# A fused transformer layer on one core: an older tile's work moved inside the last attention pair, one low part and one output tile placed elsewhere

## Chip, core and metric

The kernel runs on one core of one Trainium2 chip. The metric is device time in microseconds, from launch to the last result in memory. Three runs of the kernel before gave 302.24, 303.06 and 301.3 us, median 302.24 us.

## What is computed

Images of 8 samples are cut into 64 patches each and projected to 256 channels; 77 text rows are put behind them, so there are 8 x 141 = 1128 rows of 256. Then comes an attention block without a softmax over positions, and a mixture of 8 experts, of which each row takes two, plus a shared expert. Cut to what matters:

```python
h = concat([tok(x), txt], axis=1)                      # 8 x 141 x 256
# attention on a = layernorm(h), 16 heads of 16
q = softplus(gelu(a @ q_w1.T + q_b1) @ q_w2.T + q_b2)  # k alike
v, g = gelu(a @ v_w.T + v_b), gelu(a @ g_w.T + g_b)
z = 1.0 / (einsum('bhcn,bhc->bhn', q, k.sum(-1)) * SCALE + 256)
A = einsum('bhcn,bhcm->bhnm', q, k)
out = (einsum('bhnm,bhdm->bhdn', A, v) * SCALE + v) * z
h = h + (out.reshape(b, n, 256) * g) @ p_w.T + p_b
# feed-forward on f = layernorm(h)
w = softmax of the two best of f @ Wg                  # 2 of 8 experts
y = sum_e w[e] * (silu(f @ W1[e]) * (f @ W2[e])) @ W3[e]
h = h + y + (silu(f @ Ws1) * (f @ Ws2)) @ Ws3
```

## The kernel before

Every engine has an instruction list of its own, written out by hand, and waits on semaphores by hand. Products of fp32 operands are made from a high and a low part (names ending in h and l), in three passes; the low part is the value less the high part and is made by VectorE (DVE) or GpSimd (POOL).

The attention runs over TI = 4 pairs of samples (gp = 0 to 3). For each pair TensorE does gram(gp) (q times k), sums (matmuls of one column, behind DVE's masked), spread (the inverse denominators over a bank, behind DVE's inverses) and mixed(gp) (the product with v, behind DVE's scaled). mixed raises at_o once for the first sample with the odd rows and once for the second. DVE then does gate_mix, SyncE (SP) stores the result to mix_dram (mix_out), and loads it back as 128-row tiles xs (load_rows, semaphore ld_xs), since the rows of a sample and the rows of a tile don't match. There are TF = 9 tiles, grouped in twos (GROUPS). mix_turn(k) on TensorE transposes the tiles of group k, ScalarE copies them (mix_copy), project(k) multiplies by p_w, and DVE's stream(k) adds this to the rows hb and takes their statistics. In pairs 0 to 2 TensorE has the second layer of q and k for the next pair (layer2) between these steps; in pair 3 it has none, as nxt is empty. Group 2 is turned and projected behind the loop, ahead of nine spins. A spin is a product of the identity with itself into a column range that nobody reads. The spins are followed by mix_turn(3), three spins, turn2(0), turn2(1) (transposes of the normalized rows x2), project(3) and so on, up to shared_up(0), which begins the shared expert.

On ScalarE (ACT) shared_high(0) makes the high part of the shared weights, into ws12h. That tile lies where mm3 lies, which mixed reads.

The expert slots: the rows are sorted by expert and worked in SLOTS = 25 slots of 128 rows. Per slot s TensorE does x_turn, up (two products, semaphores sl_a and sl_b), h_turn and down. DVE does x_low(s), h_prod(s) (after ScalarE's silu) and h_low(s). Before the first slots DVE has still to make low parts of the expert weights: low12(e) of W1 and W2, low3(e) of W3, counted by we_l, and shared_add(i), which adds the shared expert's output of tile i to hb when TensorE's shared_down(i) has released it (s_dn). The first four tiles are done before the slots, tiles 4 to 8 behind them.

The tail: when the last slot is scattered to y_dram, its rows are loaded back as tiles yb, two halves per row. For tiles below ON_PE DVE adds both halves to hb (combine(i), two adds). For tiles in ON_PE TensorE adds the halves to the shared expert's sum in its own bank (pair_sum), and one DVE add, shared_add(i, o_r), finishes the tile. SP stores each tile on o_r.

Of the kernel before, what the change touches and what calls it, by code (L numbers as in the profile page):

```python
# [13 lines left out]
B, CH, IMG = 8, 3, 128  # L14
# [12 lines left out]
E = 8  # L27
# [10 lines left out]
UT = B + UR  # L38
# [3 lines left out]
TI = B // 2  # L42
# [4 lines left out]
TF = -(-T // P)  # L47
# [11 lines left out]
def fused_layer(nc, x, txt, Wp, tok_b, q_w1, q_b1, q_w2, q_b2, k_w1, k_b1, k_w2, k_b2, v_w, v_b,  # L59
# [11 lines left out]
    with ExitStack() as ctx:  # L71
# [290 lines left out]
        POOL12 = (0, 1, 2)  # L362
        EARLY = 2 * (TI - 1)
        DOWN = (6, 7, 2, 3, 4, 5, 6, 0, 1)
        ON_PE = (TF - 2, TF - 1)
        BEFORE_SLOTS = 4
        FIRST3 = 4

# [247 lines left out]
        def _(act):  # L616
# [121 lines left out]

            act.wait_ge(ld_ws, 16 * 5)
            act.wait_ge(ws_z, 2)  # L740
            act.wait_ge(at_m3, B)
            shared_high(0)
            deviations(0, EARLY)
            act.wait_ge(ld_we, 16 * 2 * E)
            act.wait_ge(at_g, 3 * TI)
            high12(0)
            act.wait_ge(at_o, 2 * TI)
            act.wait_ge(mix_out[B - 2], 32)
            act.wait_ge(mix_out[B - 1], 32)
            shared_high(1)  # L750
# [83 lines left out]
        def _(dve):  # L834
# [229 lines left out]
            def low12(e):  # L1064

                dve.wait_ge(we_h, e + 1)
                dve.tensor_tensor(w12l[:, e, :, :], w12[:, e, :, :], w12h[:, e, :, :], ALU.subtract).then_inc(we_l, 1)
# [121 lines left out]
            def x_low(s, j):  # L1189
                dve.wait_ge(sl_xh, s + 1)  # L1190
                dve.tensor_tensor(sl_xTl[:, j, :].rearrange("p (k c) -> p k c", k=KC), ps[:, 4 * j:4 * j + 2, 384:512],
                                  sl_xTh[:, j, :].rearrange("p (k c) -> p k c", k=KC), ALU.subtract).then_inc(sl_xl, 1)

            def shared_add(i, done=s_o):
                n = rows_of(i)
                dve.wait_ge(s_dn, i + 1)
                dve.tensor_tensor(hb[0:n, i, :], ps[0:n, DOWN[i], 0:C], hb[0:n, i, :], ALU.add).then_inc(done, 1)
# [9 lines left out]
            for e in range(2, FIRST3):  # L1207
                low3(e)
            x_low(0, 0)
            shared_add(3)  # L1210
            for e in range(FIRST3, E - 1):
                low3(e)
            x_low(1, 1)

            def h_low(s, j):
                dve.wait_ge(sl_hh, s + 1)
# [2 lines left out]
            def h_prod(s, j):  # L1219
                dve.wait_ge(sl_si, s + 1)  # L1220
                dve.wait_ge(sl_b, s + 1)
                dve.tensor_tensor(sl_h[:, j, :], sl_s[:, j, :], ps[:, 4 * j + 1, 0:H], ALU.mult).then_inc(sl_hr, 1)  # L1222
# [4 lines left out]
                h_prod(s + 1, 1 - j)  # L1227

            h_prod(0, 0)
            low12(E - 1)  # L1230
            dve_body(0, 0)
            low3(E - 1)
# [28 lines left out]
        def _(pe):  # L1261
            pe.wait_ge(k_ready, CONSTS)

            def spin(n, bank):

                for _ in range(n):
                    pe.matmul(ps[:, bank, C:C + P], ident[:, :], ident[:, :], start=True, stop=True)
# [107 lines left out]
            def layer2(v):  # L1375
                if v >= 2:
                    pe.wait_ge(sp_y, v - 1)
                for n, (src, w) in enumerate((((q1Th, q1Tl), QW2), ((k1Th, k1Tl), KW2))):
                    ins = token_major(ps[:, 4 + v % 2, n * C:(n + 1) * C], src, *SOFT[v], w)
                ins.then_inc(sp, 1)  # L1380
# [115 lines left out]
            for gp in range(TI):  # L1496
                nxt = SOFT_OF[gp + 1] if gp + 1 < TI else ()
                gram(gp)
                for v in nxt[0:1]:
                    layer2(v)  # L1500
                sums(2 * gp)
                sums(2 * gp + 1)
                for v in nxt[1:2]:
                    layer2(v)
                spread(2 * gp)
                spread(2 * gp + 1)
                for v in nxt[2:]:
                    layer2(v)
                if gp >= 1 and nxt:
                    mix_turn(gp - 1)  # L1510
                mixed(gp)
                if gp >= 1 and nxt:
                    project(gp - 1)


# [13 lines left out]
                                            start=(k + a == 0), stop=(k == KC - 1 and a == 2))  # L1529
                ins.then_inc(s_up, 1)  # L1530

            pe.wait_ge(sp_y, UT)
            mix_turn(TI - 2)
            project(TI - 2)
            spin(9, 5)
            mix_turn(TI - 1)
            spin(3, 5)
# [194 lines left out]
```

## Time and profile before

| | |
|---|---|
| median of three runs | 302.24 us (301.3 to 303.06) |
| the profiled execution | 302.33 us, of which the span is 300.6 us |
| mean granted TensorE clock | 0.983 |
| TensorE (PE) busy | 275.3 us, 92% of the span |
| VectorE (DVE) busy | 164.4 us, 55% |
| ScalarE (ACT) busy | 129.3 us, 43% |
| GpSimd (POOL) busy | 85.4 us, 28% |
| chain that ended last | PE 77%, DVE 9%, SP's queue 6%, DMA 4% |

Times count from the start of the span, in us. A row of a timeline gives start, duration, engine, line, operation, what it writes and reads, the count, and in brackets the idle time ahead of it and what ended it. In the chain of waits each row is start, duration and what ran. A fp32 product of TensorE shows as two records, so nine spins are 18 rows. Ends of matmuls are modelled. PEclk is the granted clock in tenths in the page's slices of 7.5 us, and as a fraction of 2.4 GHz elsewhere. mm2 and mm3 show as mm, xn2 as xn, W1/W2 and W3 as w.

### The profile page before, as it was taken

The numbers are of one execution on the slowest core, as the hardware profiler recorded it, in microseconds if no ns is written. First come the engines' busy times: TensorE is split into PE (matmuls) and PEld (weight loads), VectorE is DVE, ScalarE is ACT, GpSimd is POOL, SyncE is SP. The second block draws the span as 40 slices with busy tenths as digits, with TensorE's granted clock in tenths as the row PEclk, the third lists the DMA queues.
The fourth block names the chain that finished last, engine by engine and source line by source line (L and its number), as shares of the span: only waits on it lengthen the run. The fifth ranks groups of instructions, "written<-read, shape, count | busy, mean of one in ns | idle before, by whom it ended". The sixth has DMA issues, their size and how long they took to land.

```text
span 300.6 us, 5496 instructions
## 1 busy us (share of the span) xinstructions
PE 275.3 (92%) x1801; PEld 252.6 (84%) x1802; DVE 164.4 (55%) x399; ACT 129.3 (43%) x241; POOL 85.4 (28%) x105
## 2 busy tenths in 40 slices
PE   2858989999999979789999999799999999999996
PEld 2856878899888877689999987699999999999864
DVE  0045688547678753984365989853333333334244
ACT  2113456469835504862262296244444444444100
POOL 9501200070000200039000023245555555553300
PEclk9979999999999977999999999999999999999999
DMA  6986216991044554795000001112111121100086
GB/s 186 188 216 223 66 26 199 376 394 53 0 58 56 181 107 68 229 332 170 2 0 0 3 4 32 38 58 79 57 61 58 59 73 48 35 21 2 0 270 194
DMA packets 42441, 31.72 MB, mean 106 GB/s; under 512 B 21498, under 2 KB 39932, under 8 KB 42406
## 3 DMA queue, kind: packets, MB, share of 16 engines
q1 hardware_dynamic: 38046, 23.43, 27.0%
q0 software_dynamic: 2800, 5.42, 6.2%
q10 hardware_dynamic: 1576, 2.62, 3.1%
q8 instruction: 12, 0.20, 0.3%
q14 instruction: 7, 0.06, 0.1%
HBM read 24.96 MB, written 9.05 MB: 113 GB/s over the span
## 4 chain that ended last, share of the span: by engine, by line
PE 77%; DVE 9%; SPq 6%; DMA 4%; issue 2%; ACT 2%; DVEq 0%
PE ps L1626 15%; PE ps L1528 10%; PE ps L1644 9%; PE ps L1607 9%; PE ps L1371 7%; PE ps L1362 7%; SPq L447 5%; DMA wnat<-in_L_attn_p_w_dram 4%; PE ps L1634 3%; PE ps L1464 2%; PE ps L1591 2%; PE ps L1327 2%; PE ps L1390 1%; PE ps L1579 1%; PE ps L1406 1%
## 5 line engine op out<-in xcount | busy, mean ns | idle before, releaser
L597 POOL DMA_INDIRECT sl_x<-xn_dram,idx x25 | 27.2, 1089 | 52.3 <-issue 42.8
L610 POOL DMA_INDIRECT y_dram<-sl_y,idx x25 | 25.6, 1025 | 37.6 <-ACT sl_y L804 29.4
L1626 PE MATMUL ps<-w12h,sl_xTh 128*128 x100 | 34.4, 344 | 0.0
L1217 DVE TENSOR_TENSOR sl_hTl<-ps,sl_hTh 128x384 fp32r<-128x384 f32 x25 | 13.9, 557 | 36.0 <-ACT sl_hTh L798 36.0
L1626 PE MATMUL ps<-w12h,sl_xTl 128*128 x100 | 32.2, 322 | 0.0
L1626 PE MATMUL ps<-w12l,sl_xTh 128*128 x100 | 32.2, 322 | 0.0
L804 ACT ACTIVATE sl_y<-ps,gate 128x256 f32<-128x256 f32 x25 | 11.9, 475 | 42.3 <-PE ps L1644 42.3
L1607 PE MATMUL ps<-ws,hsT 128*128 128x256 f32 (+3 forms) x108 | 26.9, 393 | 0.0
L1528 PE MATMUL ps<-x2Th,ws12h 128*128 128x384 f32 (+1 forms) x72 | 24.7, 343 | 1.0 <-DVE hsT L1061 0.8
L1607 PEld LDWEIGHTS ps<-ws,hsT 128*128 128x128 f32 (+3 forms) x108 | 18.7, 187 | 7.0 <-issue 5.0
L1528 PE MATMUL ps<-x2Tl,ws12h 128*128 128x384 f32 (+1 forms) x72 | 23.9, 332 | 0.0
L1528 PE MATMUL ps<-x2Th,ws12l 128*128 128x384 f32 (+1 forms) x72 | 23.9, 332 | 0.0
L1222 DVE TENSOR_TENSOR sl_h<-sl_s,ps 128x352 f32<-128x352 f32 x25 | 13.0, 521 | 16.2 <-PE ps L1626 16.2
L1644 PE MATMUL ps<-w3h,sl_hTh 128*128 x75 | 21.2, 283 | 0.0
L1644 PE MATMUL ps<-w3l,sl_hTh 128*128 x75 | 21.2, 283 | 0.0
L1644 PE MATMUL ps<-w3h,sl_hTl 128*128 x75 | 21.2, 283 | 0.0
L728 ACT ACTIVATE sil<-ps 128x384 f32<-128x384 f32 (+3 forms) x18 | 8.7, 484 | 26.4 <-PE ps L1528 26.4
L1626 PEld LDWEIGHTS ps<-w12h,sl_xTh 128*128 128x128 f32 x100 | 18.8, 188 | 0.3 <-issue 0.3
L1626 PEld LDWEIGHTS ps<-w12l,sl_xTh 128*128 128x128 f32 x100 | 18.9, 189 | 0.0
L1626 PEld LDWEIGHTS ps<-w12h,sl_xTl 128*128 128x128 f32 x100 | 18.8, 188 | 0.0
L588 POOL TENSOR_TENSOR w12l<-w,w12h 128x1408 fp32r<-128x1408 f32 x3 | 9.6, 3232 | 29.6 <-DVE xn L994 29.6
L794 ACT ACTIVATE sl_s<-ps 128x352 f32<-128x352 f32 x25 | 11.6, 466 | 11.1 <-PE ps L1626 11.1
(240 smaller groups left out, 697.2 us busy)
## 6 DMA issues: line engine op xcount, KB each, us to landing
w<-in_L_ffn_W_dram SPq DMA_DIRECT2D x16, 352.0 KB, 8.2
w<-in_L_ffn_W_dram SPq DMA_DIRECT2D x8, 256.0 KB, 3.5
xn_dram<-xn SPq DMA_DIRECT2D x2, 768.0 KB
ws<-in_L_ffn_Ws_dram SPq DMA_DIRECT2D x2, 704.0 KB, 4.7
hb<-h_dram SPq DMA_DIRECT2D x1, 1024.0 KB
mix_dram<-og SPq DMA_DIRECT2D x8, 128.0 KB
xs<-mix_dram SPq DMA_DIRECT2D x8, 128.0 KB, 2.0
yb<-y_dram SPq DMA_DIRECT2D x4, 256.0 KB, 5.1
```

The lines of the kernel that those rows point to most:

```text
L447: sp_.dma_start(wnat[:, n, :, :], w.rearrange("(k p) c -> p k c", p=P)).then_inc(ld_wn, 16)
L597: pool.indirect_dma_start(out=sl_x[:, s % 2, :], out_offset=None, in_=xn_dram, in_offset=bass.IndirectOffsetOnAxis(ap=idx[:, s:s + 1], axi ...
L610: pool.indirect_dma_start(out=y_dram, out_offset=bass.IndirectOffsetOnAxis(ap=idx[:, s:s + 1], axis=0), in_=sl_y[:, s % 2, :], in_offset=N ...
L804: act.activation(sl_y[:, j, :], ps[:, 4 * j + 3, 0:C], ACT.Copy, scale=gate[:, bass.ds(s, 1)]).then_inc(sl_yr, 1)
L1217: dve.tensor_tensor(sl_hTl[:, j, :], ps[:, 4 * j + 2, 0:KH * P], sl_hTh[:, j, :], ALU.subtract).then_inc(sl_hl, 1)
L1222: dve.tensor_tensor(sl_h[:, j, :], sl_s[:, j, :], ps[:, 4 * j + 1, 0:H], ALU.mult).then_inc(sl_hr, 1)
L1362: ins = pe.matmul(by_batch(ps[:, 4 + n % 4, :], c), lhs, rhs, start=(k + a == 0), stop=(k == KC - 1 and a == 2))
L1371: ins = pe.matmul(out, unit(lhs, k, kind, n), rhs, start=(k + a == 0), stop=(k == KC - 1 and a == 2))
L1528: ins = pe.matmul(ps[:, PAIR[v % 2] + n, 0:rows_in(cs)], lhs[:, n, k, ms], rhs[:, k, cs], start=(k + a == 0), stop=(k == KC - 1 and a == 2))
L1607: ins = pe.matmul(ps[0:n, DOWN[i], 0:C], hsT[0:r, c, k, c0:c0 + n], ws3[0:r, k, :], start=(k == 0), stop=(k == KS - 1 and i not in ON_PE))
L1626: ins = pe.matmul(ps[:, 4 * j + n, 0:H], x[:, j, k * P:(k + 1) * P], w[:, at12], start=(k == 0 and w is w12hf and x is sl_xTh), stop=(k == ...
L1644: ins = pe.matmul(ps[:, 4 * j + 3, 0:C], h[:, j, k * P:(k + 1) * P], w[:, at3], start=(k == 0 and w is w3hf and h is sl_hTh), stop=(k == K ...
```

## The change

ON_PE is (8,) for (7, 8): tile 7 is finished by combine on DVE, and its shared_add stands with those of tiles 4 to 6 in front of all combines. ScalarE's shared_high(0) waits for at_o (all of mixed) in place of at_m3. DVE does x_low(1,1) straight behind x_low(0,0), and low3(6) behind h_prod(0,0). TensorE in pair 3 does four spins ahead of sums and three ahead of spread, then mix_turn(2) ahead of mixed(3) and project(2) behind it; those two are gone from behind the loop.

```diff
-        ON_PE = (TF - 2, TF - 1)
+        ON_PE = (TF - 1,)
@@ scalar
-            act.wait_ge(at_m3, B)
+            act.wait_ge(at_o, 2 * TI)
             shared_high(0)
             deviations(0, EARLY)
             act.wait_ge(ld_we, 16 * 2 * E)
             act.wait_ge(at_g, 3 * TI)
             high12(0)
-            act.wait_ge(at_o, 2 * TI)
@@ vector
             x_low(0, 0)
+            x_low(1, 1)
             shared_add(3)
-            for e in range(FIRST3, E - 1):
+            for e in range(FIRST3, E - 2):
                 low3(e)
-            x_low(1, 1)
...
             h_prod(0, 0)
+            low3(E - 2)
             low12(E - 1)
             dve_body(0, 0)
             low3(E - 1)
@@ tensor
                 gram(gp)
                 for v in nxt[0:1]:
                     layer2(v)
+                if not nxt:
+                    pe.wait_ge(sp_y, UT)
+                    spin(4, 5)
                 sums(2 * gp)
                 sums(2 * gp + 1)
                 for v in nxt[1:2]:
                     layer2(v)
+                if not nxt:
+                    spin(3, 5)
                 spread(2 * gp)
                 spread(2 * gp + 1)
                 for v in nxt[2:]:
                     layer2(v)
-                if gp >= 1 and nxt:
+                if gp >= 1:
                     mix_turn(gp - 1)
                 mixed(gp)
-                if gp >= 1 and nxt:
+                if gp >= 1:
                     project(gp - 1)
...
-            pe.wait_ge(sp_y, UT)
-            mix_turn(TI - 2)
-            project(TI - 2)
             spin(9, 5)
             mix_turn(TI - 1)
             spin(3, 5)
```

## Rows read from the trace of the kernel before

**Rows 1.** The page's slices: granted clock of TensorE in tenths

```profile
PEclk9979999999999977999999999999999999999999
```

**Rows 2.** Chain of waits behind the last slot: start, us, what

```profile
296.00 1.94 PE ps L1691 x8
...
297.97 0.43 DVE hb L1197
```

**Rows 3.** Timeline of DVE behind the last slot

```profile
287.13 0.42 DVE L1197 TENSOR_TENSOR hb<-ps,hb 128x256 f32<-128x256 f32 x1 [2.56 <-PE ps L1607]
...
290.12 0.42 DVE L1197 TENSOR_TENSOR hb<-ps,hb 128x256 f32<-128x256 f32 x1 [2.56 <-PE ps L1607]
290.46 5.65 DVE L1246 TENSOR_TENSOR hb<-hb,yb 128x256 f32<-128x256 f32 x14
297.10 0.42 DVE L1197 TENSOR_TENSOR hb<-ps,hb 128x256 f32<-128x256 f32 x1 [1.00 <-PE ps L1691]
```

**Rows 4.** Tile yb, loads of the scattered rows, issued 286.0 to 288.0

```profile
DMA to landing us min/median/max: 3.5/5.2/7.8
```

**Rows 5.** Timeline of TensorE and DVE around slots 0 and 1

```profile
189.07 2.68 DVE L1071 TENSOR_TENSOR w3l<-w,w3h 128x768 fp32r<-128x768 f32 x3
...
190.50 0.32 PE L1626 MATMUL ps<-w12h,sl_xTl 128*128 x1
...
192.01 0.51 DVE L1222 TENSOR_TENSOR sl_h<-sl_s,ps 128x352 f32<-128x352 f32 x1
192.44 1.62 DVE L1067 TENSOR_TENSOR w12l<-w,w12h 128x1408 fp32r<-128x1408 f32 x1
...
193.97 0.55 DVE L1217 TENSOR_TENSOR sl_hTl<-ps,sl_hTh 128x384 fp32r<-128x384 f32 x1
...
195.09 0.28 PE L1644 MATMUL ps<-w3h,sl_hTh 128*128 x1
```

**Rows 6.** Timeline behind the last pair: spins, stream(2), mix_turn(3), x2_low(0)

```profile
119.19 2.17 PE L1267 MATMUL ps<-ident 128*128 128x128 f32 x18
119.39 0.76 DVE L978 TENSOR_TENSOR hb<-ps,hb 128x256 f32<-128x256 f32 x2 [2.89 <-PE ps L1464]
...
123.35 0.44 PE L1449 MATMUL ps<-ident,xs 128*128 128x128 f32 x2 [1.77 <-DMA xs<-mix_dram]
...
125.23 0.75 DVE L1040 TENSOR_TENSOR x2Tl<-ps,x2Th 128x256 fp32r<-128x256 f32 x2
```

**Rows 7.** Timeline of TensorE in pair 3: sums, spread, mixed, mix_turn(2)

```profile
108.62 0.61 PE L1406 MATMUL ps<-ones,mm 128*128 128x1 f32 x4 [0.97 <-DVE mm L936]
...
110.86 2.08 PE L1414 MATMUL ps<-ident,zr 128*128 128x128 f32 x8 [0.46 <-DVE zr L946]
...
112.73 1.16 PE L1427 MATMUL ps<-mm,vT 128*128 128x128 f32 x4
...
113.81 1.07 PE L1436 MATMUL ps<-mm,vT 128*32 128x128 f32 x8
...
115.83 0.85 PE L1449 MATMUL ps<-ident,xs 128*128 128x128 f32 x4
```

**Rows 8.** Windows: length, busy per engine (count), PEclk, DMA share, GB/s

```profile
107.00:109.50 2.50, 1.34 (x14) 1.07 (x13) 2.36 (x9) 0.00 (x0) 0.00 (x0) 1.00 0.39 43
...
112.70:116.00 3.30, 3.30 (x19) 2.63 (x18) 1.28 (x3) 0.00 (x0) 0.00 (x0) 0.50 0.13 38
...
121.50:123.30 1.80, 0.08 (x1) 0.00 (x0) 1.76 (x7) 1.80 (x2) 0.00 (x0) 1.00 0.68 198
```

**Rows 9.** Load of tile 5: SP's timeline, and the answer on tile xs

```profile
111.70 0.33 SPq L421 DMA_DIRECT2D xs<-mix_dram  x1
...
DMA to landing us min/median/max: 2.0/2.0/2.0
```

**Rows 10.** Timeline of TensorE in pair 2: the same steps of mixed

```profile
102.07 0.68 PE L1427 MATMUL ps<-mm,vT 128*128 128x128 f32 x4
102.69 0.63 PE L1436 MATMUL ps<-mm,vT 128*32 128x128 f32 x8
```

## Prediction

> **What bounds the kernel now.** I read the page first, then the chain of waits around the three places that the diff touches, then the timeline of each engine there. In the page's slices TensorE is the busy engine nearly everywhere, and its granted clock shows one dent in the middle of the kernel [rows 1]. The three places are the last attention pair (103 to 130 us), the start of the expert slots (187 to 197 us) and the tail behind the last slot (282 us to the end). In between the chain runs through TensorE with a fixed period per slot, so what the first two places gain or lose arrives at the end one for one.
>
> The profiled execution took 302.33 us: a span of 300.6 us and 1.73 us around it. The median of the three runs is 302.24 us, so the sum below is made on 302.33 and stands 0.1 us above the median.
>
> **Part 1, the tail (ON_PE).** Today TensorE sums tiles 7 and 8 of the routed results itself (pair_sum). Its eight matmuls of 1.94 us end at 297.94, and one DVE add of 0.43 us follows [rows 2]. DVE meanwhile adds the shared part of tile 6 at 290.12, then does 14 combine adds for tiles 0 to 6 in 5.65 us, 0.404 us from one to the next, and is then idle for 1.00 us [rows 3]. With ON_PE = (8,) the loop of shared adds ahead of the combines runs over tiles 4 to 7, not 4 to 6. So DVE, which works in order, waits for shared_down(7) before its first combine. TensorE's tiles are 2.99 us apart, by the adds behind them (tile 5 at 287.13 and tile 6 at 290.12 [rows 3]). Tile 7 is then due at 290.12 + 2.99 = 293.1. From there: the shared add (0.35 until the next starts), 16 combine adds x 0.404 = 6.46, and the shared add of tile 8 (0.43): 293.10 + 0.35 + 6.46 + 0.43 = 300.34. Today that last add ends at 297.97 + 0.43 = 298.40 [rows 2]; the last store follows it at once. **Cost: +1.95 us.** TensorE's saving (four of the eight matmuls, about 1.0 us) is worth nothing, since it starts them at 296.00 [rows 2] and would end at 297.0, long before DVE. The loads of the y rows hide: they land at most 7.8 us after their issue from 286.0 on [rows 4], so the tail is set by DVE alone. Bounds: if the stores, now closer together (0.8 us apart, the last two 0.45), queue up, 2.25; if tile 7's down projection comes 0.25 earlier than tile 6's did, 1.7. Tile 7's two adds that leave TensorE take 0.81 us of the 1.95; the rest is that the 14 others start late.
>
> The row has one add end 0.42 us after its start, but the next starts after 0.404. The Trainium skill (VectorE: DVE Perf Modes, The TRN2 errata) gives an fp32 tensor_tensor of N elements (N + 151)/0.96 ns, which is 424 ns for N = 256. As a spacing this would make the estimate of the 16 adds 6.78 us and the cost 2.27 us; no term here uses it.
>
> **Part 2, slot 0 (low3(6) and x_low(1,1)).** Today DVE does three low3 of 0.89 us each from 189.07, then x_low(1,1), and only then h_prod(0,0) at 192.01. Its inputs are ready with the last matmul of up(0), at 190.50 + 0.32 = 190.82 [rows 5]. After the change x_low(1,1) (0.4 us) lies in the pause ahead of shared_add(3), in which DVE waits for TensorE's shared_down(3) in any case and which I take to hold it (if it doesn't, at most 0.4 is lost); two low3 end at about 190.86, and h_prod starts at about 190.9, 1.1 us earlier. The second term comes behind it. DVE then does low3(6) (0.87 from start to start) and low12(7) (1.53) before h_low(0,0), which started at 193.97 and took 0.55 [rows 5]. It moves by -1.1 + 0.87 = -0.23 only and ends at 194.29. up(1) on TensorE ends 1.1 us earlier, at about 194.0, so down(0), whose first matmul stood at 195.09 [rows 5], now waits for h_low: it starts at about 194.29 + 0.15. **Gain: 0.65 us.** Bounds: 0.2 (if more than this waits behind h_low) and 1.1 (if h_low doesn't end last). The next steps have room: x_low(2) and h_prod(1) on DVE end at about 195.1, and down(0) at 195.5.
>
> **Part 3, the last attention pair.** Three edits act together.
>
> *Fillers.* One spin costs 2.17 / 9 = 0.24 us [rows 6]. Four take 0.97 and fill the 0.97 us ahead of sums(6), where TensorE waits for DVE [rows 7]. Three take 0.72 and lie in the pause of 0.46 ahead of spread(6) [rows 7]. So they cost between 0 and 0.3 us. What they buy is clock. Between 107.0 and 109.5 TensorE was busy 1.34 of 2.50 us, much of it with matmuls of one column; behind that the granted clock is 0.50 (1.2 GHz) and stays there in 112.7 to 116 [rows 8]. Later a stretch of 2.17 us of spins is followed by 1.80 us with TensorE idle, and the clock stays at 1.00 (2.4 GHz) [rows 6, 8]. The changed kernel looks like the latter, so I take it that the clock stays up.
>
> *The moved mix_turn(2).* It now stands ahead of mixed(3), and it waits for the loads of tiles 4 and 5 from mix_dram. The load of tile 5 is issued at 111.70 and lands 2.0 us later, at 113.70 [rows 9]. Nothing ahead of it moves, since it hangs on pair 2. Today mixed(3) starts at 112.73 and mix_turn(2) only at 115.83, when the load is long there [rows 7]. Queued behind the new wait on TensorE is the whole of mixed(3), and behind that the gating, the stores to mix_dram, and the loads of tiles 6 and 7. With two transposes (0.3 us) after the landing mixed(3) starts at 114.0, 1.27 us later than today. Its first release (rows and the first batch) came 113.81 + 1.07 - 112.73 = 2.15 us after its start at the low clock [rows 7]; the same step of pair 2 at the high clock took 102.69 + 0.63 - 102.07 = 1.25 [rows 10]. So the fillers give 0.90 back: the release stands at 115.25 for 114.88, +0.37. I take +0.3 for the loads of tiles 6 to 8 and mix_turn(3), which stood at 123.35 [rows 6].
>
> *The moved project(2).* It now follows mixed(3) at once, from 114.0 + 1.9 (mixed(3) whole at the high clock) to about 117.8, and so stream(2) on DVE, which began at 119.39, begins 1.5 us earlier [rows 6]. That chain ran through DVE to x2_low(0) at 125.23 [rows 6]. But x2_low(0) also needs turn2(0), which TensorE does behind mix_turn(3) and three spins: 123.35 + 0.44 + 0.72 + 0.3 for its transposes + 0.35 for ScalarE's copy = 125.2, no slack against 125.23. So the DVE chain leads by 1.5 us, then waits, and the load takes its place as the bound. ScalarE's new wait (at_o for at_m3) holds shared_high(0), and queued behind it deviations(0) and high12(0), until mixed(3) ends at about 115.9. I cost it at nothing: shared_high(0) takes 1.5 us and is done by 117.4, and deviations(0) waits for stream(2), at 119.4, in any case. Without that cover each us of delay there would be a us for DVE's normed(0). **Sum of part 3: +0.2 us**, between -0.3 and +1.4.
>
> On TensorE's order a rule bears: the Trainium skill (TensorE: Matmul & The Clock Gate, Part 3: Packing small matmuls) says matmuls start and end strictly in program order. By it mixed(3) can't pass the waiting transposes; if it could, the time would be that of the third case below.
>
> **Sum.** +1.95 - 0.65 + 0.2 = +1.5 us on 302.33: 303.8 us.
>
> **Rivals.** *The clock falls all the same* (during the pause from about 111.7 to 113.7, in which TensorE has two transposes only). Then mixed(3) starts at 114.15 and its release comes 2.15 later, at 116.3, +1.4 on today; project(2) is slow too. Part 3 costs 1.3, and the time is 302.33 + 1.95 - 0.65 + 1.3 = 304.9. For it speaks that the pause is of the same kind as the one ahead of today's fall. *The pause goes away, and the kernel isn't slower:* the load of tile 5 lands by 112.1, before TensorE is through with spread(7). Then mixed(3) starts at about 112.4 at the high clock, and its release comes at 113.6, 1.3 us earlier; the DVE chain, 1.5 us earlier, lets this through. The sum is +1.95 - 0.65 - 1.3 = 0.0: 302.3. It decides once the landing is 1.6 us earlier than 113.70, against which stands that nothing ahead of it is touched. *The tail's price isn't paid:* if DVE were ready for tile 8 as today, the time would be 302.33 - 0.65 + 0.2 = 301.9. The program order of DVE speaks against it.
>
> **Chances.** Forecast 0.55, clock falls 0.27, early load 0.08, no price in the tail 0.05, something else 0.05. A measurement of this kernel can tell about 0.5% (1.5 us) from no change. The forecast lies just at that bound (303.75), so it goes to slower a little more than half; the second case goes there wholly: slower 0.60, same 0.34, faster 0.06. The range reaches from the early load to the case of the fallen clock with 0.3 us for the stores: 302.4 to 305.2.
>
> **What would show it.** In the changed profile: one DVE shared add at about 293 and 16 combines behind it without a pause, TensorE idle at the end; a pause of TensorE before mix_turn(2) that ends with the load of tile 5, and the clock of that stretch; h_prod(0,0) about 1.1 us and down(0) about 0.65 us closer to the end of up(0). I am wrong if the combines begin before shared_down(7), or if the wait for tile 5 is short.

## The result, and the profile after

The changed kernel is slower than the kernel before. Six runs gave a median of 306.93 us (305.98 to 310.19) against 302.99 us (301.3 to 303.53) for six of before: a ratio of 1.0154, with a 95% interval of 1.0102 to 1.0206. The forecast was 303.8 us, +0.5%; the range ended at 305.2. The sign was there, and the term of the tail, but the loss is about three times as large (0.0154 of 302.99 is 4.7 us, for +1.5). The profiled execution took 306.43 us, with a span of 304.7 us. In the ratios of this document a run more than 1.5% above the fastest of its kernel is left out, and since the clock fell in some of these runs and not in others, the ratios of e4_attn_22 (four of twelve left out), e8_attn_28 (three) and e5_fill (two) are low: over all their runs the medians lie 1.07%, 0.95% and 0.31% above that of before.

The three places of the prediction, in the order of time. First the chain of waits through and behind the last pair (start, us, what), which answers to [rows 6, 7 and 9]:

```profile
113.87 0.44 PE ps L1449 x2
...
117.56 4.08 DMA mix_dram<-ogr
...
122.10 2.28 DMA xs<-mix_dram
...
124.42 0.69 PE ps L1449 x2
125.11 1.28 PE ps L1267 x6
126.39 0.85 PE ps L1474 x4
127.25 2.81 PE ps L1464 x8
```

TensorE waits for tile 5 until 113.87, as forecast (113.70), and the wait for tile 7 now ends at 124.42 and not at 123.35 [rows 6]. The chain lies on the transfers there, no longer on project(2) and DVE, as it did before (chain of waits of before):

```profile
119.39 0.76 DVE hb L978 x2
...
121.62 2.03 DVE xn L994 x6
```

From mix_turn(3) to the first product of shared_up(0) it takes 124.42 to 132.28, that is 7.86 us; before it was 123.35 to 129.75, 6.40 us.

TensorE's timeline in pair 3, which answers to [rows 7]:

```profile
107.43 1.16 PE L1267 MATMUL ps<-ident 128*128 128x128 f32 x8
108.47 0.61 PE L1406 MATMUL ps<-ones,mm 128*128 128x1 f32 x4
...
109.74 0.91 PE L1267 MATMUL ps<-ident 128*128 128x128 f32 x6
110.49 1.06 PE L1414 MATMUL ps<-ident,zr 128*128 128x128 f32 x8
...
113.87 0.44 PE L1449 MATMUL ps<-ident,xs 128*128 128x128 f32 x2 [0.89 <-DMA xs<-mix_dram]
114.14 0.61 PE L1427 MATMUL ps<-mm,vT 128*128 128x128 f32 x4
114.68 0.63 PE L1436 MATMUL ps<-mm,vT 128*32 128x128 f32 x8
```

The spins fill the pauses, spread takes 1.06 us for 2.08, and mixed(3) runs at the high clock from 114.14. Windows of one us (length, busy per engine, granted clock, DMA share, GB/s) show where the clock did fall:

```profile
112.00:113.00 1.00, 0.44 (x2) 0.20 (x2) 0.00 (x1) 0.00 (x0) 0.00 (x0) 1.00 0.10 29
...
120.00:121.00 1.00, 0.00 (x0) 0.00 (x0) 1.00 (x4) 0.95 (x1) 0.00 (x0) 1.00 0.53 133
121.00:122.00 1.00, 0.15 (x1) 0.16 (x2) 1.00 (x5) 0.28 (x1) 0.00 (x0) 1.00 0.01 3
122.00:123.00 1.00, 0.28 (x2) 0.04 (x1) 1.00 (x1) 1.00 (x1) 0.00 (x0) 0.74 0.02 8
123.00:124.00 1.00, 0.00 (x0) 0.00 (x0) 0.64 (x1) 0.21 (x1) 0.00 (x0) 0.50 0.76 227
```

Not in the pause at 112, where the prediction's first rival had it, but in the next one. (The moment differs between executions: in the profile of e8_attn_28, with the same steps up to here, the clock is low from 114.3 to 117.7 us, right behind the first pause.) With mix_turn(2) and project(2) gone from there, TensorE has nothing but two transposes from 119.7 to 124.4 us. The clock falls to 0.50 (1.2 GHz) within that pause, and the row of project(3) then reads 2.81 us.

DVE at slots 0 and 1, which answers to [rows 5]:

```profile
191.25 0.42 DVE L1196 TENSOR_TENSOR hb<-ps,hb 128x256 f32<-128x256 f32 x1 [0.55 <-PE ps L1609]
191.59 1.82 DVE L1070 TENSOR_TENSOR w3l<-w,w3h 128x768 fp32r<-128x768 f32 x2
193.44 0.52 DVE L1221 TENSOR_TENSOR sl_h<-sl_s,ps 128x352 f32<-128x352 f32 x1
193.88 0.95 DVE L1070 TENSOR_TENSOR w3l<-w,w3h 128x768 fp32r<-128x768 f32 x1
194.75 1.62 DVE L1066 TENSOR_TENSOR w12l<-w,w12h 128x1408 fp32r<-128x1408 f32 x1
196.28 0.55 DVE L1216 TENSOR_TENSOR sl_hTl<-ps,sl_hTh 128x384 fp32r<-128x384 f32 x1
```

And the tail on DVE, which answers to [rows 3]:

```profile
292.25 0.42 DVE L1196 TENSOR_TENSOR hb<-ps,hb 128x256 f32<-128x256 f32 x1 [2.56 <-PE ps L1609]
295.24 0.42 DVE L1196 TENSOR_TENSOR hb<-ps,hb 128x256 f32<-128x256 f32 x1 [2.56 <-PE ps L1609]
295.58 6.43 DVE L1246 TENSOR_TENSOR hb<-hb,yb 128x256 f32<-128x256 f32 x16
301.93 0.42 DVE L1196 TENSOR_TENSOR hb<-ps,hb 104x256 f32<-104x256 f32 x1
```

Sixteen combine adds without a pause, behind tile 7's shared add, as the prediction drew it.

Where the 4.1 us between the two profiled spans lie: shared_up(0) starts 2.53 us later (132.28 for 129.75). That still stands at the last shared add ahead of the slots, 191.25 for 188.73. At the first one behind the slots it is 2.14 (286.29 for 284.15), so the slots gave 0.38 back. The last add ends at 302.35 for 298.40, 3.95 later, so the tail took 1.81. The last 0.15 is the last store.

### The profile page after: what moved, and what is told of

It is laid out like the page before. It is cut to its first block, busy times and chain, and to the rows that moved or that the text cites. A ratio compares the mean times of both kernels' runs of the same rounds, so it can differ in the third digit from the quotient of the medians.

```text
span 304.7 us, 5519 instructions
## 1 busy us (share of the span) xinstructions
PE 276.1 (91%) x1811; PEld 252.4 (83%) x1812; DVE 165.2 (54%) x401; ACT 129.7 (43%) x241; POOL 86.1 (28%) x105
## 4 chain that ended last, share of the span: by engine, by line
PE 72%; DVE 8%; SPq 7%; DMA 7%; issue 3%; ACT 2%; DVEq 0%
PE ps L1628 15%; PE ps L1533 10%; PE ps L1646 9%; PE ps L1609 8%; PE ps L1371 7%; PE ps L1362 7%; SPq L447 5%; DMA wnat<-in_L_attn_p_w_dram 4%; PE ps L1636 3%; DMA mix_dram<-ogr 2%; PE ps L1464 2%; PE ps L1593 2%; PE ps L1327 2%; DMA xs<-mix_dram 1%; DVE hb L1246 1%
## 5 line engine op out<-in xcount | busy, mean ns | idle before, releaser
L597 POOL DMA_INDIRECT sl_x<-xn_dram,idx x25 | 27.9, 1117 | 51.0 <-issue 42.5
```

The source lines that it names most:

```text
L597: pool.indirect_dma_start(out=sl_x[:, s % 2, :], out_offset=None, in_=xn_dram, in_offset=bass.IndirectOffsetOnAxis(ap=idx[:, s:s + 1], axi ...
```

## The experiments

A ratio is to the kernel before, run beside it on the same chip, with its 95% interval. The kernel before had medians of 300.5 to 301.2 us there, and its single runs spread over 299 to 304 us; the clock falls at other moments in each execution. So what is under about 1 us is read from inside the profiles (distances from a common point, one execution for each kernel), and ratios carry the verdicts. Two kernels that weren't run side by side are compared by their ratios to before.

### One part at a time

e1_tail:

```diff
-        ON_PE = (TF - 2, TF - 1)
+        ON_PE = (TF - 1,)
```

> The kernel before with ON_PE = (8,) alone. My sum priced this at +1.95 us: DVE starts its combines behind shared_down(7), does 16 of them in about 6.45 us without a pause, and ends on the shared add of tile 8. Theory (the tail carries half of the loss): +1.9 to +2.0 us, about +0.65%, behind the last slot, nothing ahead of it. Rival (the tail was hidden and the loss lies all in the attention pair): under +0.5 us.

Ratio 1.0073 (1.0045 to 1.0101), +2.2 us. The tail costs what the sum said, and the rival falls. In its profile the first shared add behind the slots starts at 286.91 and the last add ends at 302.98, 16.07 us for 14.25 before.

e2_slot:

```diff
             x_low(0, 0)
+            x_low(1, 1)
             shared_add(3)
-            for e in range(FIRST3, E - 1):
+            for e in range(FIRST3, E - 2):
                 low3(e)
-            x_low(1, 1)
...
             h_prod(0, 0)
+            low3(E - 2)
             low12(E - 1)
```

> The kernel before with the order of x_low(1,1) and low3(6) on DVE alone changed. Theory: h_prod(0,0) starts 1.1 us closer to the end of up(0), down(0) 0.5 to 0.65 us closer, and of that 0.4 to 0.65 us is left at the end of the slots: -0.2%. Rival (the later low parts give it back in slots 1 and 2): 0.0 us.

Ratio 1.0003 (0.9976 to 1.0030): the timing can't tell 0.4 us from nothing. Its profile has 95.08 us from the last shared add ahead of the slots to the first one behind them (188.58 to 283.66), where before has 95.42: 0.34 us less. That agrees with the 0.38 of the changed kernel. But in five later kernels with the slot part and a shift of TensorE's code (e12, e13, e15, e17, e18) this distance is 95.33, 95.74, 95.30, 95.36 and 95.34. The three that differ from another kernel by the slot part and little else gain 0.08 to 0.15 us on it (e12 on e11, e15 on e14, e18 on e16: 95.47, 95.38 and 95.46). So the gain is not a fixed one.

e3_attn: the spins of pair 3, the moved mix_turn(2) and project(2), and ScalarE's wait, nothing else.

```diff
-            act.wait_ge(at_m3, B)
+            act.wait_ge(at_o, 2 * TI)
             shared_high(0)
...
-            act.wait_ge(at_o, 2 * TI)
...
+                if not nxt:
+                    pe.wait_ge(sp_y, UT)
+                    spin(4, 5)
                 sums(2 * gp)
...
+                if not nxt:
+                    spin(3, 5)
                 spread(2 * gp)
...
-                if gp >= 1 and nxt:
+                if gp >= 1:
                     mix_turn(gp - 1)
                 mixed(gp)
-                if gp >= 1 and nxt:
+                if gp >= 1:
                     project(gp - 1)
...
-            pe.wait_ge(sp_y, UT)
-            mix_turn(TI - 2)
-            project(TI - 2)
             spin(9, 5)
```

> The kernel before with the edits of the last attention pair alone (seven spins, mix_turn(2) and project(2) moved, ScalarE's wait). The trace of the changed kernel shows TensorE without work from 119.7 to 124.4 us and a low clock from 122.7 to 129.2. Theory (the moved work had kept TensorE busy ahead of mix_turn(3); without it the clock falls, and the path from mix_turn(3) to shared_up(0) runs at the low clock): +2.0 to +2.9 us at shared_up(0). Rival (what costs is the late load of tile 7 alone, which follows the late mixed(3)): +0.4 to +1.1 us.

Ratio 1.0121 (1.0084 to 1.0158), +3.6 us. The part that the sum had at +0.2 us is the larger half of the loss. It is more than even the theory's upper end, so something beside the clock is in it. Its profile says where: from the first store of pair 2 to shared_up(0) it takes 28.39 us for 25.08. Of the 3.31 us, 0.65 lie ahead of the first store of pair 3 (the late mixed(3)), 1.44 between this store and mix_turn(3), and 1.22 behind that, at the low clock.

e6_move: e3_attn without the seven spins.

```diff
-                if not nxt:
-                    pe.wait_ge(sp_y, UT)
-                    spin(4, 5)
...
-                if not nxt:
-                    spin(3, 5)
```

> The kernel before with mix_turn(2) and project(2) moved (and ScalarE's wait) and no new spins in pair 3. Theory: TensorE's pause between spread(7) and the landing of tile 5 lies in front of mixed(3), which then runs at the low clock; the release comes 1.4 us later than before, and the clock has not risen or falls again ahead of mix_turn(3): +2.5 to +5 us on before, more than e3_attn. Rival (the spins do the harm in e3_attn): under +1 us.

Ratio 1.0131 (1.0081 to 1.0181), inside the theory's 2.5 to 5 us, though not clearly more than e3_attn. In its profile the first store of pair 3 is issued 12.36 us behind the first store of pair 2 (117.01 against 104.65). Before it is 10.71 (115.38 against 104.67), with the spins in the changed kernel 11.29 (115.81 against 104.52). So the move alone makes mixed(3) 1.65 us late, and the spins take that down to 0.58. The forecast for the release was +1.4 and +0.37.

### The clock ahead of mix_turn(3)

e4_attn_22 is e3_attn with more spins in the long pause:

```diff
-            spin(9, 5)
+            spin(22, 5)
```

> The kernel of e3_attn with 22 spins for the 9 ahead of mix_turn(3), about 3.1 us more of them, which end before tile 7 lands. Theory (clock): the clock stays at 1.00 behind mix_turn(3), the stretch from its last transposes to shared_up(0) goes back from 8.1 to about 6.4 us, and the kernel gets 1.5 to 1.9 us faster than e3_attn. Rival (the late load is all): same as e3_attn within 0.3 us.

Ratio 1.0052 (1.0015 to 1.0090), 1.0121 without them. The medians are nearer: 304.14 and 304.62 us, and the twelve runs lie between 300.52 and 306.45. So the gain over e3_attn is not clear of the noise. In its profile the spins ended at 122.8, TensorE paused for 1.77 us, and the clock fell at 125.9, in the middle of the stretch. A profile doesn't decide here, so the pause was filled wholly.

e8_attn_28:

```diff
-            spin(9, 5)
+            spin(28, 5)
```

> e3_attn with 28 spins for the 9, so that TensorE is busy until about 124.3 us, when tile 7 lands. In e4_attn_22 the clock still fell in the pause of 1.77 us that was left. Theory (clock): it stays at 1.00 up to shared_up(0), and the kernel is 1.5 to 2 us faster than e3_attn, that is +0.8 to +1.8 us on before, the late load being what is left. Rival (the late load is all, and the clock costs nothing): +3 to +3.6 us on before, as e3_attn.

Ratio 1.0078 (1.0038 to 1.0119), +2.3 us (+2.9 by the median of all twelve runs): between the two expectations. Its profile shows both sides (TensorE's timeline):

```profile
118.42 6.41 PE L1266 MATMUL ps<-ident 128*128 128x128 f32 x56
124.67 0.60 PE L1448 MATMUL ps<-ident,xs 128*128 128x128 f32 x4
...
126.21 1.89 PE L1463 MATMUL ps<-pwT,xsT 128*128 128x256 f32 x8
...
131.14 0.41 PE L1532 MATMUL ps<-x2Th,ws12h 128*128 128x384 f32 x1 [0.21 <-DVE x2Tl L1039]
```

The clock is 1.00 from 119 us on, project(3) takes 1.89 us, and mix_turn(3) to shared_up(0) takes 131.14 - 124.67 = 6.47 us, against 7.62 in e3_attn (125.38 to 133.00) and 6.40 before. So the low clock costs 1.15 us of that stretch in e3_attn (7.62 - 6.47) and 1.46 in the changed kernel (7.86 - 6.40). But 28 spins are too many: there is no pause ahead of mix_turn(3) at all, and it is late by itself.

### The spins without the move

e5_fill is the kernel before with the seven spins alone (the two edits of e3_attn that add spins). e5_fill_14 has also:

```diff
-            spin(9, 5)
+            spin(14, 5)
```

> The kernel before with the seven spins of pair 3 alone; mix_turn(2) and project(2) stay behind mixed(3). Theory (the spins hold the clock, the moved steps do the harm): mixed(3) runs at 2.4 GHz and starts about 0.8 us earlier, its first release comes 1.6 us earlier, and the kernel is 0.5 to 1.6 us faster than before, the less the more often the clock falls in the longer pause ahead of mix_turn(3). Rival (the spins themselves cost, or hold nothing): same as before or slower.

> e5_fill with 14 spins for the 9 ahead of mix_turn(3), 1.2 us more, which end before tile 7 lands. Theory: the pause of TensorE ahead of mix_turn(3) is as long as in the kernel before, the clock stays up behind it, and this is the fastest of the kernels: 1.0 to 1.6 us faster than before. Rival (the clock behind mix_turn(3) isn't what counts): same as e5_fill.

Ratios 1.0018 (0.9986 to 1.0050) and 1.0015 (0.9984 to 1.0047). Both missed. In the profile of e5_fill_14 the first half of the theory holds: the first store of pair 3 is issued at 112.83, 8.92 us behind that of pair 2, for 10.71 before. But mix_turn(3)'s second tile comes at 121.88, 17.97 us behind the first store of pair 2, for 18.68. Of 1.8 us gained, 1.1 are lost between the store and the load. The rest is lost to the clock. The second half of the theory didn't hold in this execution (TensorE's timeline, and the window of 121 to 122):

```profile
121.88 0.69 PE L1449 MATMUL ps<-ident,xs 128*128 128x128 f32 x2 [2.29 <-DMA xs<-mix_dram]
```

```profile
121.00:122.00 1.00, 0.12 (x1) 0.12 (x2) 1.00 (x1) 0.00 (x0) 0.00 (x0) 0.78 0.83 177
```

The pause was 2.29 us for 1.77 before, the clock fell in it, and from there to shared_up(0) it took 7.47 us for 6.40. For the 1.1 us behind the store, SyncE's timelines show where; first before, then e3_attn:

```profile
115.84 0.81 SPq L488 DMA_DIRECT2D mix_dram<-ogr  x1
...
117.13 0.95 SPq L488 DMA_DIRECT2D mix_dram<-ogr  x1
...
120.74 0.33 SPq L421 DMA_DIRECT2D xs<-mix_dram  x1
```

```profile
116.44 2.52 SPq L488 DMA_DIRECT2D mix_dram<-ogr  x1
...
119.42 0.91 SPq L488 DMA_DIRECT2D mix_dram<-ogr  x1
```

One issue takes 2.52 us for 0.81, and everything behind it is 1.7 us later. The same is seen in e4_attn_22 (1.95), e5_fill (2.50), e5_fill_14 (2.40) and e8_attn_28 (2.29), and in none of before, e1_tail, e2_slot and e6_move. What the five share is a row in the DMA view beside the stores, here of e3_attn, 117 to 118:

```profile
q1 hardware_dynamic: 1661, 0.11, 89.9%
q8 instruction: 1, 0.02, 6.0%
```

A single packet of the instruction queue of 16 KB takes 6% of one us on 16 engines, that is one engine for 1 us, in the middle of the 64-byte pieces of the stores. In the four kernels without the long issue the packet comes at 124.6 us or later. In the changed kernel it comes at 118.7, just behind the issues, which take 0.81 and 0.92; there the stretch from the last issue to the load of tile 7 is longer by 0.93 us (122.10 - 117.56 = 4.54 for 120.74 - 117.13 = 3.61). That it is TensorE's code is an inference from this: it moves when TensorE has more instructions. It isn't set by the number of instructions ahead alone, though: the packet in pair 2 comes at 105.5 in e3_attn and at 101.6 in e4_attn_22, which differ only in spins behind it. The next runs test it.

### Moving the packet

Products that nobody reads, at TensorE's very start, shift its later code. In e9_before_early, on the kernel before:

```diff
+            for _ in range(12):
+                pe.matmul(ps[:, TI - 1, C:C + 1], ident[:, :], ident[:, 0:1], start=True, stop=True)
+
             pe.wait_ge(ld_wp, 16)
```

> A control: the kernel before with 12 more products of the identity with one column at TensorE's very start. They compute nothing that is used; they push every later instruction of TensorE back by 48 places in its code. In the trace of before the 16 KB packets of the instruction queue come at 105.3 and 127.7 us, clear of the stores of the last pair (115.4 to 118.8). Theory: same as before within 0.3 us. If the extra instructions cost by themselves, it is slower.

Ratio 1.0033 (1.0003 to 1.0063), +1.0 us. The control missed, and in the telling way: the packet moved from 128.1 to 117.6 us, into the stores, and one issue is long in this kernel too (SyncE's timeline; the packet's row in the DMA view of 117 to 118 reads as in e3_attn):

```profile
115.44 0.81 SPq L488 DMA_DIRECT2D mix_dram<-ogr  x1
...
116.72 2.35 SPq L488 DMA_DIRECT2D mix_dram<-ogr  x1
```

The shift does more than this, so the +1.0 us is not the price of one packet. From the first store of pair 2 to shared_up(0) this profile has 26.19 us for 25.08: 0.60 less up to the first store of pair 3 (a packet left the stores of pair 2 as well, from 105.7 to 97.2 us), 0.94 more from there to mix_turn(3), and 0.77 more behind it, where the clock fell at 124.3.

e10_attn_early is e3_attn with the same edit, and e11_fill_early is e5_fill_14 with it:

> e3_attn with the same 12 small products at the start. In all profiles with the seven spins a 16 KB packet of the instruction queue (about 1 us on one DMA engine) falls into 114.8 to 118.7 us, among the stores of the last pair, and SyncE's issue of one store of the odd rows takes 1.9 to 2.5 us there for 0.8 to 0.95; in the four profiles without the spins neither is seen. Theory (the packet holds up the stores that are spread over the same engines): with TensorE's code shifted by 48 places the packet comes about 2 us earlier, before the stores, the issues take 0.8 to 0.95, and the kernel is 1.0 to 1.7 us faster than e3_attn (+2 to +2.5 us on before). Rival (packet and stall have another common cause, such as the clock): as e3_attn, +3.6 us.

> e5_fill_14 with the same 12 small products. In its profile the first store of pair 3 was issued 2.55 us earlier than in before, and a store issue of 2.40 us gave most of it back. Theory (packet): the long issue is gone, mix_turn(3) comes about 1.5 us earlier, and the kernel is 1 to 2 us faster than before. Rival: as e5_fill_14, +0.4 us on before.

e10_attn_early: 1.0034 (1.0003 to 1.0065), where e3_attn had 1.0121. That is 2.6 us back, more than the theory's 1.0 to 1.7, for an edit that only adds work. The packet is at 113.5 us, while no other transfer runs (DMA view of 113 to 114), and the issues are short:

```profile
q8 instruction: 1, 0.02, 8.8%
```

```profile
114.71 0.82 SPq L488 DMA_DIRECT2D mix_dram<-ogr  x1
...
116.00 0.92 SPq L488 DMA_DIRECT2D mix_dram<-ogr  x1
```

More than the packet of pair 3 is in the 2.6 us. The packet that before and e3_attn have in the stores of pair 2 (at 105.7 and 105.5 us) moved too, and the issue there takes 1.53 us for 2.94, so tile 5 lands sooner behind pair 2. By the profiles of e10 and e3_attn the first store of pair 3 comes 1.28 us closer to that of pair 2, mix_turn(3) 1.60 closer to the first store of pair 3, and shared_up(0) 0.27 closer to mix_turn(3). So the packet of pair 3 is about half of what is gained there.

e11_fill_early: 1.0005 (0.9970 to 1.0040), a miss. The packet moved to 113.5 us, but here the stores begin at 113.14, and one issue still takes 1.81 us. And the clock fell at 123.1.

All profiles together give the clearest sight of the packet. From the issue of the last store of pair 3 to that of the load of tile 7, 15 of them take 3.56 to 3.67 us. The five others are the changed kernel, with the packet just behind the issues (4.54), and the four in which the last issue itself is a long one (4.74 to 5.09: e5_fill, e5_fill_14, e8 and e9). And where the packet began ahead of the first issue of 64-byte pieces, that issue is the longer, the more of the packet reaches into it: nothing or 0.11 us in e18 and e17 (0.81 us), 0.25 and 0.28 in e10 and e16 (0.82 and 0.85), 0.41 in e13 (1.00), 0.65 in e12 (1.23), 1.24 in e11 (1.81).

e12_fill_slot_early is e11_fill_early with the slot part:

> e11_fill_early and the slot part of the change. Theory: the two gains add up; the slot part gave 0.34 us between the last shared add ahead of the slots and the first one behind them in its own profile: 0.3 to 0.4 us faster than e11_fill_early. Rival: no difference.

0.9987 (0.9952 to 1.0022). The difference of 0.2% is a little more than the theory names, but the intervals overlap, and the way through the slots is only 0.14 us shorter in the profiles (95.33 for 95.47). In e12's profiled execution, the shortest of all with a span of 297.9 us, the clock stayed at 1.00 from 14.7 to 298.1 us.

e13_full_early is the changed kernel with the 12 products:

> The changed kernel with the 12 small products at TensorE's start. Theory (packet): the 16 KB packet leaves the stores of the last pair, and the changed kernel gets about 2 to 2.7 us faster, to +0.4 to +0.7% on before, which is the tail's 2 us less the slot part. Rival: as the changed kernel, +1.5%.

1.0103 (1.0071 to 1.0136), for 1.0154. About 1.5 us back, which is the direction but not the size: outside the theory's 0.4 to 0.7%, and the two intervals overlap (the changed kernel's begins at 1.0102). Its issues are short (1.00 and 0.91), mix_turn(3) comes 17.96 us behind the first store of pair 2, for 19.90 in the changed kernel; 1.19 of that come from pair 2, where a long issue went as well (1.92 us for 3.37), and 0.75 from pair 3. But the clock still falls in the pause, and the stretch to shared_up(0) takes 8.22 us (121.87 to 130.09).

e14_before_early24 and e15_fill_slot_early24 have 24 products for 12, on before and on e12:

```diff
-            for _ in range(12):
+            for _ in range(24):
```

> The kernel before with 24 small products at the start. With 12 the packet fell to 117 us, into the stores, one store's issue took 2.35 us, and the kernel was slower by 0.3% (about 1.0 us). Theory (where the packet falls is what counts): with twice the shift it falls ahead of the stores, the issues take 0.8 to 0.95, and the kernel is as fast as before within 0.2%, though it does twice the extra work. Rival (the extra instructions cost): +0.5% or more.

> e12_fill_slot_early with 24 small products for 12. There the packet at 112 us still drew one store's issue out to 1.23 us. Theory: with the packet 2 us earlier that is gone too, and this is 0.3 to 0.6% faster than before. Rival: as e12, -0.1%.

1.0143 (1.0112 to 1.0174) and 1.0103 (1.0066 to 1.0141), both misses. The issues are 0.81 to 0.95 as expected. But SyncE's timeline shows the price elsewhere, at the first store of pair 2, ahead of everything that was changed; first before, then e14:

```profile
104.67 0.37 SPq L486 DMA_DIRECT2D mix_dram<-og  x1
```

```profile
106.60 0.37 SPq L486 DMA_DIRECT2D mix_dram<-og  x1
```

It is 1.9 us late; with 12 products it was at 104.87. From there to shared_up(0) e14 takes 24.91 us (to 131.51), before 25.08, e9 26.19 (104.87 to 131.06). So 24 extra products do cost, in the first 105 us, and the rival holds for the whole kernel, while the stretch with the packet behaves as the theory says. TensorE's timelines show why twelve are nearly free: they take 5.28 us from 5.72 us on, and before has pauses of 0.80 and 3.00 us a little later, in which TensorE waits for the image tiles. The 24 take 10.40 us, and DVE, which then waits for TensorE, is 2.0 us late by 36 us.

### The clock again, with the packet away

e16_attn_early_16 is e10_attn_early with 16 spins ahead of mix_turn(3), and e17_full_early_16 is e13_full_early with them:

```diff
-            spin(9, 5)
+            spin(16, 5)
```

> e10_attn_early with 16 spins for the 9 ahead of mix_turn(3), 1.7 us more. In e10's profile the clock fell at about 122 us, inside the pause. Theory (clock): the pause is filled up to the load, the clock stays at 1.00, and the kernel is 0.5 to 1.5 us faster than e10_attn_early. Rival (clock costs nothing on the path): same as e10.

> e13_full_early (the changed kernel with TensorE's code shifted by 12 small products) with 16 spins for the 9 ahead of mix_turn(3). Theory (clock): as in e16 against e10 this gives 1.2 to 1.5 us, and the kernel comes to +0.5 to +0.65% on before, where only the tail (+2 us) less the slot part is left. Rival (no effect of the clock on the path): as e13, +1.0%.

e16: 0.9985 (0.9960 to 1.0010) for 1.0034. e17: 1.0058 (1.0022 to 1.0094) for 1.0103. Both give about 1.4 us, as expected, though the intervals of each pair overlap. In e17's profile the clock is at 1.00 from mix_turn(3) on (windows), and project(3) is short (TensorE's timeline):

```profile
121.00:123.00 2.00, 1.59 (x13) 1.58 (x14) 0.56 (x1) 0.82 (x2) 0.00 (x0) 1.00 0.78 220
123.00:125.00 2.00, 2.00 (x13) 1.76 (x12) 1.81 (x3) 1.76 (x4) 0.00 (x0) 1.00 0.85 264
```

```profile
121.41 0.44 PE L1452 MATMUL ps<-ident,xs 128*128 128x128 f32 x2 [1.64 <-DMA xs<-mix_dram]
...
122.79 1.89 PE L1467 MATMUL ps<-pwT,xsT 128*128 128x256 f32 x8
...
127.72 0.41 PE L1536 MATMUL ps<-x2Th,ws12h 128*128 128x384 f32 x1 [0.21 <-DVE x2Tl L1039]
```

From 121.41 to 127.72 are 6.31 us. What is left of e17's 1.7 us is the tail's 2 us. The profile of e16 happened to be an execution in which the clock fell at 123.3. Its twelve runs show the gain instead: six have a mean granted clock of 0.999 or 1.000 and take 299.6 us in the mean, the six others take 301.2, while none of e10's runs has a mean clock above 0.994.

e18_attn_slot_early_16 leaves out the tail edit: e16 with the slot part.

> e16_attn_early_16 with the slot part added: everything of the change but the tail edit, with the code shift and the 16 spins. Theory (parts add up): 0.35 us faster than e16, that is -0.2 to -0.4% on before. Rival: as e16 or slower.

0.9943 (0.9911 to 0.9974), median 299.42 against 301.19 us: the one kernel of these that beats the kernel before clearly. It is the change without ON_PE, with 16 spins for 9 and with TensorE's code shifted. Against e16 it is 0.4% faster; the intervals of the two just overlap, and the slots give only 0.12 us of it in the profiles (95.34 for 95.46).

## Why the prediction was right and wrong

**The tail: right.** Forecast +1.95 us; the profile has 1.81, e1_tail +2.2 (1.4 to 3.0 by its interval). Tile 7's shared add, 16 adds in 6.43 us for the 6.46 of the sum, no pause. The third rival, the tail's price unpaid, is out. The formula of the Trainium skill (VectorE: DVE Perf Modes, The TRN2 errata) that stood beside it, (N + 151)/0.96 ns, is met by the duration of one add (0.42 us), while the spacing is 6.43/16 = 0.402 us; by the trace the spacing is what adds up.

**Slot 0: the step right, the end of it not.** h_prod(0,0) starts 2.19 us behind the shared add for 3.28, 1.09 earlier (forecast 1.1). The first matmul of down(0) stands at 196.98, 5.73 behind it for 6.36, 0.63 earlier (forecast 0.65). But the next slot's first down is 3.79 us behind that one, for 3.55 before, and in every profile with the slot part this first step is 3.78 to 3.84. So 0.24 of the gain is gone one slot later, 0.38 is left here, and less in other kernels. The prediction said that the next steps have room; they don't wholly. The 0.24 is not a wait for DVE: TensorE's rows spread it over down(0), which now starts behind a wait (1.05 us for 0.96), the step from there to h_turn(1) (0.21 for 0.12) and h_turn(1) (0.38 for 0.33). In the five kernels with the shift and the slot part, the step between the third and the fourth slot's down takes 3.67 to 3.90 us for 3.55 as well. Why was not tried.

**The last pair: the step that failed.** It was priced at +0.2, and it was +2.5 in the profile and +3.6 in e3_attn. Its first steps held: tile 5 ends the wait at 113.87 (forecast 113.70), mixed(3) starts at 114.14 at the high clock (forecast 114.0), DVE's chain goes ahead by 1.7 us and then waits (forecast 1.5). The error lies in "so I take it that the clock stays up" and in the stretch behind mix_turn(3), which I let run as before:

- *The pause that was made longer.* I moved project(2) and mix_turn(2) away from in front of the wait for tile 7, and counted what they do where they arrive, not what they did where they stood. They had kept TensorE busy from 115.8 to 119.35. Without them the spins end at 119.7 for 121.4, tile 7 comes no sooner, and a pause of 1.8 us becomes one of 4.7. The row that I leaned on (1.80 us idle, clock 1.00 [rows 8]) was of the very pause that the change lengthens, and it was one execution: in e4_attn_22 the clock fell 0.9 us behind a pause of 1.77 us. Cost in the changed kernel: 7.86 - 6.40 = 1.46 us. Shown by e8 (6.47 us with the clock up) and e17 (6.31, for e13's 8.22), and by the timings of e16 and e17 (about 1.4 us back each). My rival with a fallen clock had the right kind of cost, at 1.1 us more than the forecast, in another pause than that of the profiled execution.
- *The code packet.* Nothing in the prediction spoke of it. In the changed kernel's profile the stretch from the first store of pair 3 to mix_turn(3) is 8.61 us for 7.97, 0.64 more; in e3_attn's 9.41, 1.44 more. With the packet ahead of the stores it is 7.81 in e10 and 7.86 in e13, and with it among them 8.91 in e9, on the kernel before. The stretch is shown so; that the packet carries TensorE's code is inferred. The timings of e9, e10 and e13 hold more than this packet, since the shift also moved the one of pair 2, and the clock falls elsewhere in their profiles.
- *The late mixed(3).* Forecast +0.37 at its release, measured 11.29 - 10.71 = 0.58 at the first store. A size slightly off.

Together 0.58 + 0.64 + 1.46, less 0.15 by which this execution was ahead when it got there, make the 2.53 us. The 0.6 us by which the ratio says more than the profiles (4.7 against 4.1) lies within the interval. ScalarE's new wait was never changed alone. In the changed kernel's profile shared_high(0) runs from 116.07 to 117.55 and deviations(0) at 119.39, ahead of the load of tile 7, so nothing there speaks against its price of nothing.

The wait that holds mixed(3) behind two transposes is in the rows as drawn, and so is the rule of the Trainium skill named with it, that matmuls keep program order (TensorE: Matmul & The Clock Gate, Part 3: Packing small matmuls): mixed(3) starts 0.27 us behind the first transpose of tile 5, though DVE had finished its own inputs at 112.00, two us earlier.

## What to carry to other kernels

Work moved out from in front of a wait is missed there. Price a move at both ends: what the gap it leaves does to the clock of everything behind the wait, and whether the pause used as evidence is one that the change itself lengthens. Adding or moving instructions also moved the packets of the instruction queue here; when a stage with small stores or a short round trip through memory gets slower with no reason in the dependencies, look for a packet of the instruction queue in it before doubting the edit, and test it with a shift that costs little by itself (twelve products of one column did here, 24 did not). And a loop bound that reads a tile list can move a wait ahead of a whole queue: here one tile more in it held up 14 adds of others.

## What the runs showed of the hardware that was not expected

One 16 KB packet of the instruction queue holds one of the 16 DMA engines for about 1 us (0.88 to 1.54 us a packet), and when it falls among the stores of pair 3, made of 64-byte pieces, the issue of such a store takes 1.8 to 2.5 us for 0.8 to 0.95. Twelve products that compute nothing, which moved the packets of both pairs, changed whole kernels by 0.3% (before against e9, slower) to 0.9% (e3 against e10, faster); not all of that is the packets. The Trainium skill (Runtime: NRT & Kernel Launch, Instruction fetch mechanics) says that code comes in 16 KiB blocks of 256 instructions and calls the cost of crossing a block mostly hidden. The size agrees with the packets here. Whether the engine that loads its code waits was not looked at; the stores beside the packet do take longer, by the figures above.

The kernel before has something like it in pair 2 without any edit. A packet comes at 105.7 us (DMA view of 105 to 106), within an issue of a store that is 2.94 us long (SyncE's timeline); in e10, with the packet moved, it is 1.53.

```profile
q8 instruction: 1, 0.02, 6.3%
```

```profile
105.08 2.94 SPq L488 DMA_DIRECT2D mix_dram<-ogr  x1
```

No dependency explains so long an issue, and it was there to be seen before the change. But a packet among the stores isn't the only thing that draws it out. In e5_fill_14 the packet comes at 100.2 us, ahead of the stores of pair 2, and the issue is still long:

```profile
104.32 3.20 SPq L488 DMA_DIRECT2D mix_dram<-ogr  x1
```

Loads of weights still move beside the stores of pair 2 (1.2 MB in all from 103.5 to 108 us in before) and not beside those of pair 3 (0.26 MB from 115.3 to 118.7, which is the stores alone). What share they have in it stays open.
